# The tail of the attention between the expert groups of the first set, and row transposes ahead of the w1/w2 matmuls

## What was changed

On PE, ACT and DVE the ten steps become eight, and what steps 8 and 9 held is called between the groups: the ranks of batches 5 and 6, the residual, variance and normalization of batch 7, the gates and routing of batches 6 and 7. SP starts to load the first set's rows when the last values matmul is done, and no longer after the residual of batch 7, whose store moves behind the first set; `fill(1)` moves behind one of the set's last stores. POOL issues 11 scatters ahead of each power in place of 14, and 84 ahead of that of batch 7. In a group, the transposes of the next group's rows are issued ahead of the w1/w2 matmuls of this one. `o_t` gets memory of its own.

```diff
--- before.py
+++ after.py
@@ -48,7 +48,7 @@
 CAP = max(hi - lo for lo, hi in PHASES) * NW + BLK
 REGION = E * CAP + SPARE * BLK
 LOADS, STORES = 4, 4
-EACH = 2 * NT
+EACH = 11
 CH, YJ = 372, 3
 YT = CH // YJ
 NPE = E // 2
@@ -142,12 +142,12 @@
     k_hi = pair("k_hi", [128, NWP], F32R)
     k_lo = pair("k_lo", [128, NWP], F32R)
     q_s = pair("q_s", [128, 2 * NQ], F32R)
-    o_t = at("o_t", [C, NWP])
     assert place[0] <= a_end
 
     place[0] = t_base
     xrow = at("xrow", [TW, NB, NT, C])
     x2_s = at("x2_s", [128, NWP], F32R)
+    o_t = at("o_t", [C, NWP])
     bn_c = at("bn_c", [TW, NT, C])
     bn_sq = at("bn_sq", [TW, NT, C])
     bn_s = at("bn_s", [TW, 4, NT])
@@ -351,8 +351,7 @@
                          yb[g % STORES][:]).then_inc(y_stored[g % STORES], 16)
 
         fill(0)
-        sp.wait_ge(h2_ready, NB)
-        store_rows(NB - 1, h2_d, h2_stored)
+        sp.wait_ge(av_done, NB * NT)
         for f, (lo, hi) in enumerate(PHASES):
             sp.wait_ge(table_ready, f + 1)
             sp.wait_ge(x_scattered[f], (hi - lo) * NT * 2 * 16)
@@ -361,11 +360,14 @@
                 load_rows(g, f)
                 if g >= G0[f] + 5:
                     store_y(g - 5, f)
-                if g == 8:
-                    fill(1)
             for g in range(G0[f + 1] - 5, G0[f + 1]):
                 store_y(g, f)
+                if g == G0[1] - 5:
+                    fill(1)
             if f == 0:
+                sp.wait_ge(h2_ready, NB)
+                store_rows(NB - 1, h2_d, h2_stored)
+            else:
 
                 sp.wait_ge(h2_stored, 32)
                 whole = (NW - CH) // YJ
@@ -482,12 +484,15 @@
             nc.gpsimd.indirect_dma_start(x_d, bass.IndirectOffsetOnAxis(ap=slot_i[0:rows, b, k, t:t + 1], axis=0),
                                          xrow[0:rows, b, t, :], None).then_inc(x_scattered[b >= PHASES[1][0]], 16)
 
-        for b in range(1, NB):
+        for b in range(1, NB - 1):
             if b >= 3:
                 for n in range((b - 3) * EACH, (b - 2) * EACH):
                     scatter_x(n)
             rstd_b(b)
-        for n in range((NB - 3) * EACH, NS * NT * 2):
+        for n in range((NB - 4) * EACH, (NS - 1) * NT * 2):
+            scatter_x(n)
+        rstd_b(NB - 1)
+        for n in range((NS - 1) * NT * 2, NS * NT * 2):
             scatter_x(n)
 
         def gather_y(b):
@@ -671,8 +676,9 @@
         query_hi(0, 0, 0)
         w_high(1)
         bands_out(NPAIR - 1)
-        for b in range(NB + 2):
+        for b in range(NB):
             step(b)
+        x2_out(NB - 2)
 
         def spread_weights():
 
@@ -720,19 +726,27 @@
 
         for f in range(2):
             first, end = G0[f], G0[f + 1]
+            if f:
+                x2_out(NB - 1)
             x_high(first)
             for g in range(first, end + 1):
-                if g == 7:
-                    dispatch_weights(NB - 1)
                 if g + 1 < end:
                     x_high(g + 1)
                 if g > first:
                     prod_out(g - 1)
                 if g < end:
                     silus(g)
-                if g == 9:
+                if g == 0:
+                    dispatch_weights(NS - 2)
+                if g == 4:
+                    squares(NB - 1)
+                if g == 6:
+                    dispatch_weights(NS - 1)
+                if g == G0[1] + 5:
+                    dispatch_weights(NB - 1)
+                if g == G0[1] + 7:
                     spread_weights()
-                if g == 11:
+                if g == G0[1] + 9:
                     weights_in()
 
         for c in range(2):
@@ -927,6 +941,8 @@
             pe.wait_ge(h2_ready, min(b + 2, NB))
             if b >= 1:
                 pe.wait_ge(rank_sb, b)
+            if b == NB - 1:
+                pe.wait_ge(table_ready, 2)
             pe.wait_ge(x2_ready, b + 1)
             for t in range(NT):
                 last = nc.tensor.matmul(ps[0:TW, 7, t * 2 * E:(t + 1) * 2 * E], x2_s[:, t * TW:(t + 1) * TW],
@@ -948,7 +964,7 @@
             if f == 0:
                 pe.wait_ge(x2_ready, NB - 2)
             else:
-                pe.wait_ge(gate_sb, NB)
+                pe.wait_ge(rank_sb, NS)
             nc.tensor.matmul(ps[:, (4, 7)[f], 0:E], ones[:], last_count[:, f, :], start=True, stop=True
                              ).then_inc(total_ps, 1)
 
@@ -1010,8 +1026,9 @@
         scores(0, 0, 1)
         bands_t(NPAIR - 1)
         window_sums(NPAIR - 1)
-        for b in range(NB + 2):
+        for b in range(NB):
             step(b)
+        norm_t(NB - 2)
 
 
         def x_in(g):
@@ -1032,6 +1049,8 @@
             pe.wait_ge(xlo_sb, g + 1)
             if g >= 2:
                 pe.wait_ge(prod_done, g - 1)
+            if g == 1 or g == G0[1]:
+                pe.wait_ge(x2_ready, NB - 1 + (g > 1))
             for j in range(GRP):
                 e = chosen_by[g][j]
                 into = ps[:, 2 + 2 * (g % 2) + j // 2, (j % 2) * 2 * HID:(j % 2 + 1) * 2 * HID]
@@ -1045,6 +1064,8 @@
             pe.wait_ge(prod_done, g + 1)
             if g:
                 pe.wait_ge(pt_sb, g)
+            else:
+                pe.wait_ge(o_sb, NB)
             for j in range(GRP):
                 last = nc.tensor.transpose(ps[:, 6, j * BLK:(j + 1) * BLK], prod[g % 2][:, j, :], ident[:])
             last.then_inc(pt_ps, 1)
@@ -1100,23 +1121,36 @@
         for f in range(2):
             first, end = G0[f], G0[f + 1]
             pe.wait_ge(table_ready, f + 1)
+            if f:
+                norm_t(NB - 1)
             x_in(first)
             chosen_by[first] = experts_of(first)
             for g in range(first, end + 2):
+                if g + 1 < end:
+                    x_in(g + 1)
                 if g < end:
                     hidden(g)
                 if g + 1 < end:
                     chosen_by[g + 1] = experts_of(g + 1)
-                    x_in(g + 1)
                 if first <= g - 1 < end:
                     prod_in(g - 1)
                 if g - 2 >= first:
                     project(g - 2)
                 if g == 1:
+                    ranks(NS - 2)
+                if g == 2:
+                    back(NB - 1)
+                if g == 3:
+                    gates(NB - 2)
+                if g == 7:
+                    ranks(NS - 1)
+                if g == 9:
                     sum_up(1)
-                if g == 3:
+                if g == 11:
                     tables(1)
-                if g == 8:
+                if g == G0[1] + 2:
+                    gates(NB - 1)
+                if g == G0[1] + 6:
                     dispatch_t()
 
         pe.wait_ge(y_ready, G0[2])
@@ -1494,8 +1528,10 @@
         mean_a(NPAIR - 1)
         dve.wait_ge(h_sb, NPAIR)
         pads()
-        for b in range(NB + 2):
+        for b in range(NB):
             step(b)
+        attended(NB - 1)
+        x2_low(NB - 2)
         for k in range(4):
             last = nc.vector.memset(yg[k][:, :, NT - 1, :], 0.0)
         last.then_inc(yg_ready, 1)
@@ -1571,6 +1607,9 @@
 
         for f in range(2):
             first, end = G0[f], G0[f + 1]
+            if f:
+                normed(NB - 1)
+                x2_low(NB - 1)
             x_low(first)
             for g in range(first, end + 2):
                 if g + 1 < end:
@@ -1579,17 +1618,36 @@
                     products(g)
                 if g - 2 >= first:
                     y_out(g - 2)
+                if g == 0:
+                    choose(NS - 2)
                 if g == 2:
+                    place_rows(NS - 2)
+                if g == 3:
+                    residual(NB - 1)
+                if g == 4:
+                    logits(NB - 2)
+                    for part in range(0, 4):
+                        route(NB - 2, part)
+                if g == 5:
+                    variance(NB - 1)
+                    for part in range(4, 11):
+                        route(NB - 2, part)
+                if g == 6:
+                    choose(NS - 1)
+                if g == 8:
+                    place_rows(NS - 1)
+                if g == 10:
                     count_blocks(1)
-                if g == 4:
+                if g == 12:
                     read_tables(1)
-                if g == 5:
-                    for part in range(0, 6):
+                if g == G0[1] + 3:
+                    logits(NB - 1)
+                    for part in range(0, 5):
                         route(NB - 1, part)
-                if g == 6:
-                    for part in range(6, 11):
+                if g == G0[1] + 4:
+                    for part in range(5, 11):
                         route(NB - 1, part)
-                if g == 7:
+                if g == G0[1] + 5:
                     dispatch()
 
         for b in range(PHASES[0][1]):
```

## What the kernel has to compute

```python
def reference(x, W_qry, W_key, v, b, q_weight, gate_w, gate_b, w1, w2, w3):
    # x (8, 750, 64); 16 experts, hidden 128
    def tok(x):                       # additive attention in a sliding window of 9
        idx = jnp.arange(742)[:, None] + jnp.arange(9)[None, :]
        x_win, x_ctr = x[:, idx], x[:, 4:4 + 742]
        key = jnp.einsum('nwsc,cu->nwsu', x_win, W_key)
        qry = jnp.einsum('nwc,cu->nwu', x_ctr, W_qry)
        score = jnp.einsum('nwsu,u->nws', jnp.tanh(qry[:, :, None, :] + key + b), v)
        return jnp.einsum('nwsc,nws->nwc', x_win, jax.nn.softmax(score, axis=2))
    def attn(z):                      # sigmoid attention over all 742 rows of a batch
        att = jax.nn.sigmoid(jnp.einsum('bnd,bmd->bnm', z @ q_weight, z))
        return jnp.einsum('bnm,bmd->bnd', att, z)
    def ffn(z):                       # the 2 best of 16 experts for every row
        probs = jax.nn.softmax(z @ gate_w + gate_b, axis=-1)
        top_probs, top_idx = jax.lax.top_k(probs, 2)
        top_probs = top_probs / jnp.sum(top_probs, axis=-1, keepdims=True)
        dispatch = jnp.sum(jax.nn.one_hot(top_idx, 16) * top_probs[..., None], axis=-2)
        h1, h2 = jnp.einsum('bsd,edh->bseh', z, w1), jnp.einsum('bsd,edh->bseh', z, w2)
        out = jnp.einsum('bseh,eho->bseo', jax.nn.silu(h1) * h2, w3)
        return jnp.einsum('bseo,bse->bso', out, dispatch)
    h = tok(x)                        # (8, 742, 64)
    h = h + attn(layernorm(h))
    return h + ffn(layernorm(h))
```

## Where the time went without the edit

| | before |
|---|---|
| time, median of 3 runs | 516.57 us (515.22 to 520.6) |
| the profiled execution: time, span | 514.68 us, 512.9 us |
| busy: PE / DVE / ACT / POOL | 355.5 / 290.9 / 184.7 / 262.8 us |
| scatters on POOL (L482), 98 | 107.9 us busy, 29.4 us idle before them |
| gathers on POOL (L499), 98 | 106.3 us busy, 90.4 us idle before them |
| w1/w2 matmuls of the groups (L1041) | 14.2 us idle before them, 14.0 of it for DVE's low half (L1546) |
| shares of the chain that ended last | POOL 32%, PE 21%, DVE 17%, issue 14%, ACT 7% |

### One profiled run, no edit

One profiled execution on the slowest core, in us unless ns is written; L12 is line 12 of the kernel. 1 busy time (PEld: TensorE's weight loads), 2 busy tenths in 40 slices (PEclk: granted clock), 3 DMA queues, 4 the chain that ended last, 5 costly groups with the idle time before them and its releaser, 6 DMA issues.

```text
span 512.9 us, 6901 instructions
## 1 busy us (share of the span) xinstructions
PE 355.5 (69%) x2069; PEld 252.8 (49%) x2069; DVE 290.9 (57%) x675; ACT 184.7 (36%) x301; POOL 262.8 (51%) x243
## 2 busy tenths in 40 slices
PE   5774967978899969768614766771799886998000
PEld 5442546734456535435313666671688774655000
DVE  1679993656378765766856476230244537787111
ACT  1297744625354535242101434230244431433000
POOL 3000140726313788787887780001777715777773
PEclk9899895879899989897655988785599995999555
DMA  2392001041110221201231132368334433111211
GB/s 59 75 169 42 1 21 41 1 97 30 33 30 5 51 48 26 43 18 32 49 63 34 41 75 55 81 146 184 69 76 99 91 64 68 19 26 39 42 36 25
DMA packets 83665, 28.28 MB, mean 55 GB/s; under 512 B 74806, under 2 KB 81445, under 8 KB 83629
## 3 DMA queue, kind: packets, MB, share of 16 engines
q1 hardware_dynamic: 73634, 19.24, 18.3%
q0 software_dynamic: 7168, 5.43, 5.6%
q10 hardware_dynamic: 2826, 3.16, 2.8%
HBM read 14.10 MB, written 10.51 MB: 48 GB/s over the span
## 4 chain that ended last, share of the span: by engine, by line
POOL 32%; PE 21%; DVE 17%; issue 14%; ACT 7%; SPq 5%; DMA 3%; POOLq 0%; ACTq 0%; DVEq 0%
POOL x_d L482 15%; POOL yg L499 11%; PE ps L1041 7%; PE ps L1022 3%; DVE xg L1546 3%; ACT xg L705 3%; POOL bn_s L463 2%; PE ps L1058 2%; ACT th L549 2%; SPq L277 2%; PE ps L838 2%; POOL ln_s L458 2%; PE ps L897 1%; SPq L334 1%; POOL ln_sq L454 1%
## 5 line engine op out<-in xcount | busy, mean ns | idle before, releaser
L499 POOL DMA_INDIRECT yg<-y_d,y_i x98 | 106.3, 1084 | 90.4 <-DMA y_d<-yb 61.2
L482 POOL DMA_INDIRECT x_d<-xrow,slot_i x98 | 107.9, 1101 | 29.4 <-issue 29.4
L620 ACT ACTIVATE att<-ps 108x744 f32<-108x744 f32 (+1 forms) x56 | 43.4, 791 | 64.6 <-PE ps L886 64.6
L897 PE MATMUL ps<-att,xs 108*64 108x372 f32 (+1 forms) x224 | 53.7, 565 | 11.1 <-DVE o_t L1305 10.3
L1546 DVE TENSOR_TENSOR xg<-ps,xg 64x512 fp32r<-64x512 f32 x29 | 19.8, 684 | 59.8 <-ACT xg L705 59.7
L705 ACT CAST xg<-ps 64x512 fp32r<-64x512 f32 x29 | 16.8, 579 | 89.2 <-PE ps L1022 89.2
L451 POOL TENSOR_TENSOR ln_c<-h_all,ln_s 108x896 f32<-108x896 f32 x4 | 9.1, 2272 | 76.4 <-DVE ln_s L1231 73.9
L1041 PE MATMUL ps<-w_hi,xg 128*128 x116 | 37.5, 346 | 14.2 <-DVE xg L1546 14.0
L886 PE MATMUL ps<-q_s,k_hi 128*108 128x372 f32 (+1 forms) x112 | 44.8, 400 | 1.8 <-DVE q_s L1298 1.8
L886 PE MATMUL ps<-q_s,k_lo 128*108 128x372 f32 (+1 forms) x112 | 40.4, 360 | 0.0
L886 PEld LDWEIGHTS ps<-q_s,k_hi 128*108 128x108 f32 (+1 forms) x112 | 20.8, 186 | 34.0 <-issue 31.4
(11 more groups left out here) (209 smaller groups left out, 736.8 us busy)
## 6 DMA issues: line engine op xcount, KB each, us to landing
xin<-x_d SPq DMA_DIRECT2D x116, 32.0 KB
y_d<-yb SPq DMA_DIRECT2D x29, 128.0 KB, 2.2
xs<-xn_all SPq DMA_DIRECT2D x16, 189.0 KB
db<-dt_d ACTq DMA_DIRECT2D x4, 744.0 KB, 10.9
w_f<-in_L_ffn_w SPq DMA_DIRECT2D x4, 512.0 KB
x_d<-xrow,slot_i POOLq DMA_INDIRECT x98, 2.3
yg<-y_d,y_i POOLq DMA_INDIRECT x98, 2.4
xk<-in_x SPq DMA_DIRECT2D x8, 174.0 KB
```

Of the source, the lines that this page charges most:

```text
L482: nc.gpsimd.indirect_dma_start(x_d, bass.IndirectOffsetOnAxis(ap=slot_i[0:rows, b, k, t:t + 1], axis=0), xrow[0:rows, b, t, :], None).then ...
L499: nc.gpsimd.indirect_dma_start(yg[b % 4][0:rows, k, t, :], None, y_d[b >= PHASES[1][0]], bass.IndirectOffsetOnAxis(ap=y_i[0:rows, b, k, t: ...
L620: nc.scalar.activation(att[n][0:tile_n(j)], ps[0:tile_n(j), 2 * n:2 * n + 2, 0:NQ], ACT.Sigmoid).then_inc(sig_done, 1)
L897: last = nc.tensor.matmul(ps[h * C:(h + 1) * C, 6, 0:NQ], xs[par][0:m, j, 0, :], att[n][0:m, h, :], start=(j == 0), stop=(j == NT - 1))
```

## Expected

A fixed tail behind the second set's last store sets the end, so storing that set earlier is the gain: 8 + 22 + 2 = 32 us, giving 484 us, with 468 to 503 us in 8 of 10 cases.

## Measured

Run time went down by 6.1%.

| | before | after |
|---|---|---|
| time, median | 515.89 us (514.45 to 520.6) | 484.57 us (484.4 to 488.04) |
| the profiled execution's span | 512.9 us | 482.6 us |
| first row transposes of the first set | 278.76 us | 241.42 us |
| last w3 matmuls of the first set end | 347.40 us | 309.73 us |
| first row transposes of the second set | 358.33 us | 316.08 us |

The ratio is 0.9394, with a 95% interval from 0.932 to 0.9468: the kernel is 31 us faster. All ratios here are formed from executions in the faster of the two states in which a kernel is seen to run, so they need not equal the quotient of the medians beside them.

What follows compares the result with a forecast made beforehand.

Steps and rivals of the forecast that it cites:

- a fixed tail behind the second set's last store: End of the kernel: last store at 426 us, POOL gathers for 77 us, last gather at 507 of 512.9; left unchanged.
- the faster steps: Attention steps: 11 scatters ahead of each power let PE and DVE limit at 18 to 19 us; 8 us over four steps.
- the earlier start of the first set: Start of the first set: SP loads once the values are done, some 4 us, without waiting for the tail; 22 us gained.
- the inserted pieces of the tail: First set, 68.6 us before: waits from inserted tail work gain as much as the lost pad stall, about 10 us.
- the stall for the pads: First set: a stall of about 10 us that the change removes, offset by the inserted waits.
- transposes ahead of the w1/w2 matmuls: Second set: issuing transposes first hides some of the 14 us that PE waits for DVE, say 5 us.
- the gap between the sets: Between first and second set: the second starts after a gap of 10.93 us; no gain was counted there.
- the second set to gain about 2 us on balance: Second set, 65.7 us before: 5 us hidden by transposes, 3 us given back to routing; 2 us in the sum.
- the routing's work on DVE: Second set: routing of the last batch, now done there, gives 3 us back.

## Afterwards

### Why the prediction came true in its sum, and where its terms were off

The main cause of the measured gain is that the first set of expert groups starts 37.3 us earlier (first row transposes at 241.42 us in place of 278.76), and that nearly everything behind it moves along. 14.6 us of it come from fewer scatters ahead of each power on POOL, 22.7 us from no longer waiting for the attention's tail. The second set then starts 42.3 us earlier, but 10.7 us are given back within it. Each of the two parts shows alone: with 11 scatters in place of 14 as the only change the kernel took 498.23 us against 516.41, and with only the tail moved between the groups 504.21 us.

- The forecast said that a fixed tail behind the second set's last store sets the end. It was right: 88.9 us before, 90.1 us after, and POOL's gathers fill it in both.
- It sized the faster steps at 8 us, expecting PE and DVE to become the limit at 18 to 19 us a step. They did become the limit, as POOL now waits 0.2 to 2.3 us for DVE before each power, but at 16.8 to 17.0 us in three steps and 19.1 us in the fourth, so the term was too small: the power of batch 6 came 14.6 us earlier. No row stood behind the 18 to 19 us. The trace before had two powers without scatters ahead of them, 16.62 us apart, with POOL waiting 15.14 us for DVE.
- It sized the earlier start of the first set at 22 us. It measured 22.7: the row transposes come 3.3 us behind the copy of the last values, where 4 were expected.
- It held that the inserted pieces of the tail cost the first set about as much as the stall for the pads had cost, some 10 us. The set took 68.3 us after 68.6, so the two did cancel, but each was about half as large: PE had waited 5.1 us for rows at the pads, and its waits for pieces of the routing and the tail grew from 2.3 to 7.9 us.
- It counted 5 us for transposes ahead of the w1/w2 matmuls. Undoing this order alone gave 488.41 us against 484.57, a difference that the intervals don't separate from none. The 11.0 us of wait for DVE's half that stand ahead of those matmuls without the new order are gone with it, but 8.1 us of wait for the same operation stand ahead of the row transposes in their place.
- It left the gap between the sets as it was. The gap shrank from 10.93 to 6.35 us. Before, SP spent 348.30 to 354.03 us on four loads of the last batch's rows ahead of the second set's row loads, with the broadcast of the last batch's expert weights running beside them. They now come behind the second set, where they take 1.48 us, and two stores of 0.91 us in all stand in their old place. With the broadcast right behind the second set's last group, where it runs beside these loads again, they took 6.20 us. So the broadcast had a cost at its old place too; how much of the 4.6 us is due to it, and how much to the loads' new place, stays open.
- It expected the second set to gain about 2 us on balance. This step failed: the set grew from 65.7 to 76.4 us. Routing of the last batch is now done between this set's groups, so the broadcast of its weights (3 MB, issued from ACT's queue at 351.7 us) runs beside this set's row loads, and PE waits 9.68 and 4.31 us for rows. The forecast priced the routing's work on DVE, and not the transfer that hangs on it. With the broadcast moved among the last batch's experts the set took 60.9 us, 4.8 us less than before the change, and the kernel 467.44 us; with it right behind the last group the loads were on time, but the last store landed after 12.79 us, and the kernel took 478.7 us.

So it was luck that the sum came so close to the measured 31 us: two gains were sized too low, by 6.6 us and 4.6 us, and the second set's loss of 10.7 in place of a gain of 2 set them off.

Transfers from different queues delayed each other here: beside the broadcast from ACT's queue, at a DMA share of 1.05, a 32 KB row load from SP's queue took 16.14 us to land, where two others on the same chain of waits took 1.75 and 3.22 us. The Trainium skill (DMA: Bandwidth & Descriptors, "Issuing engines are not separate DMA queues") says that DMAs started by ScalarE, SyncE or GpSimd end up on the same 16 DMA engines and interleave there. The trace agrees with that.

### What to carry to other kernels

Find the fixed tail at the end first, and then price a change by how much earlier it lets that tail start. On an in-order queue the number of long items ahead of a short one that others wait for can set their pace: three scatters fewer ahead of each power gave 14 us over four steps. Fewer still would not have helped by the same rate, since POOL then already waited for DVE; look for a step without such items in the trace to see what the other engines can offer. When work is moved, follow the transfers that it triggers as well as its engine time, and look at what else loads or stores at their new place.

### What the runs showed that had not been expected

- Four DMAs of 744 KB to 128 partitions fill all DMA engines for some 20 us (190 GB/s in that window, against 85 to 93 GB/s without them); a 128 KB store that otherwise lands in 2 us took 12.79 us beside them.
- POOL went on issuing its indirect gathers beside the broadcast: 15 of them, 15.13 us busy, in the 23 us in which PE waited 14 us for SP's row loads, against 13 and 13.93 us in the run without it. But their rows came late as well: in the median they landed 8.0 us after their issue in that window, against 2.5 us beside the second set in the run without it. A busy POOL showed the issuing and not the landing.
- The clock granted to PE was 1.00 (2.4 GHz) from 336 to 356 us, and 0.50 (1.2 GHz) from 365 to 369 us, right behind the 9.68 us in which PE stood still for rows. Seven of the eight w1/w2 matmuls there took 0.41 us each, where they had taken 0.28 us ahead of the wait.
